# First attention: the first 128 keys as 16-bit halves for both heads; experts' weights split in the second attention

### What does this kernel compute?

```python
# x: [16, 512, 128]; layer 0: 16 heads of 64, causal; layer 1: 16 heads of 8, 8 experts of 256
xn = layernorm(x)
q, k, v = einsum(Q, xn) * sq, einsum(K, xn) * sq, einsum(V, xn) * sv
p = softmax(where(causal, q @ k.T / 64, -inf))
x = x + einsum(W, p @ v) * (sqrt(2) / 16) + (silu(xn @ wg.T) * (xn @ wu.T)) @ wd.T   # hidden 384
xn = layernorm(x)
q, v = rotate(xn @ Wq.T), xn @ Wv.T            # the keys are a fixed table of positions
a = (softmax(q @ k_pos.T * scale) @ v) @ Wo.T + bo
out = x + a + sum(dense_w[:, e] * ((silu(xn @ w_gate[e].T) * (xn @ w_up[e].T)) @ w_down[e].T) for e in range(8))
```

### What does the change do?

In the first attention the block of the first 128 keys (a column of four of the ten 128x128 blocks) is held as 16-bit halves. For head 0 GpSimd casts the normalised probabilities' high half, VectorE subtracts for the low half, and two DMA transposes turn them; TensorE's four turns of that block are left out. For head 1 TensorE turns the block as before, ScalarE copies it out as the high half, and VectorE takes the low half from PSUM. VectorE also makes two halves of the first 128 keys' values. Weighing does the fp32 blocks first and then this block in three 16-bit products. On VectorE, y's low half comes ahead of the probabilities' low half. The experts' weights, split by GpSimd during units 4 to 9 before, come through eight buffers of 128x512 and are split from the end of the first attention on.

The diff, cut to its core:

```diff
@@ -184,6 +188,9 @@
             for u in range(UNITS):
                 at0.move(sp, u)
                 w.load_later(sp, u)
+                if u > 0:
+                    at0.turn_parts(sp, u - 1)
+            at0.turn_parts(sp, UNITS - 1)
             at1.move_queries(sp, 0)
             at1.move_maxima(sp)
             experts.store(sp)
...
@@ -205,7 +212,8 @@
             ffn.tensor_gate_up(pe, 0, 0)
             w.wait_constants(pe)
-            pe.wait_ge(at0.pT_copied, 3 * 2 * UNITS)
+            pe.wait_ge(at0.pT_copied, at0.turns_before(2 * UNITS))
+            pe.wait_ge(at0.first_lo_done, UNITS)
             at1.tensor_maxima(pe, 0, 2)
             ffn.tensor_gate_up(pe, 0, 1)
             at1.tensor_maxima(pe, 2, 4)
...
@@ -277,6 +286,8 @@
             at0.vector_units(dve)
             at0.add(dve, at0.last - 1)
+            at0.values_low(dve, at0.last)
+            at0.first_turned_low(dve, at0.last)
             at1.vector_maxima(dve, range(0, 4))
             ffn.vector_multiply(dve, 0, 0)
             at1.vector_maxima(dve, range(4, 6))
...
@@ -311,12 +322,18 @@
             for g in range(2 * UNITS):
                 if g < 2 * UNITS - 1:
                     at0.normalise(pool, g)
+                if g % 2 == 0:
+                    at0.parts_high(pool, Unit(g // 2))
                 gpsimd_behind(pool, c, g)
+            for _ in range(2):
+                c.pieces.split(pool, next(at1.pieces))
             for k in range(NHID):
                 ffn.gpsimd_gate(pool, 0, k)
             for k in range(NHID):
                 ffn.gpsimd_high(pool, 0, k)
                 ffn.low(pool, 0, k)
+            for _ in range(5):
+                c.pieces.split(pool, next(at1.pieces))
             at1.gpsimd(pool)
             for u in expert_units[:-1]:
...
@@ -350,32 +367,10 @@
     elif g == 7:
         w.low(pool, 7)
         w.split(pool, 8, 10)
-    elif g == 8:
-        w.split_piece(pool, 0)
-        w.piece_high(pool, 1)
...
-        w.split_piece(pool, 11)
+        beside.split_hidden(pool, (g - 11) // 2)
     elif g == 21:
         norm1.newton(pool, 0)
     elif g == 22:
...
@@ -509,17 +477,11 @@
                          ).then_inc(loaded["constants"], 16)
             sp.dma_start(c.rot[:, :, :, :], dram["rot"]).then_inc(loaded["constants"], 16)
             sp.dma_start(c.rank[:, :], dram["rank"]).then_inc(loaded["constants"], 16)
-        elif step < 6:
-            at = slice((step - 2) * E // 4, (step - 1) * E // 4)
-            sp.dma_start(self.moe[:, at, :, :], dram["moe"][:, at, :, :]).then_inc(
-                loaded[f"moe{step - 2}"], 16)
-        elif step < 8:
-            at = slice((step - 6) * E // 2, (step - 5) * E // 2)
-            sp.dma_start(self.moe_down[:, at, :, :], dram["moe_down"][:, at, :, :]).then_inc(
-                loaded[f"moe_down{step - 6}"], 16)
-        elif step < 8 + GH:
-            s = step - 8
+        elif step < 2 + GH:
+            s = step - 2
             sp.dma_start(c.keys[:, s, :, :], dram["keys"][:, s, :, :]).then_inc(loaded["constants"], 16)
+        elif step < 2 + GH + Pieces.SLOTS:
+            c.pieces.load(sp, step - 2 - GH)
     def load_quarter(self, eng, n):
         at = slice(n * self.QUARTER, (n + 1) * self.QUARTER)
...
+class Pieces:
+    SLOTS = 8
+    def __init__(self, nc, c, ctx):
+        def sem(n):
+            return ctx.enter_context(nc.semaphore(f"piece_{n}"))
+        self.c = c
+        self.slot = [ctx.enter_context(nc.sbuf_tensor(f"piece{n}", [P, 2 * FH], F32)) for n in range(self.SLOTS)]
+        self.loaded, self.made, self.split_done = [sem(f"loaded{n}") for n in range(self.SLOTS)], sem("made"), sem("split")
+        moe, down = (c.dram[n].rearrange("p a b d -> p (a b d)") for n in ("moe", "moe_down"))
+        hi_lo = [[t[:, :, :, :].rearrange("p a b d -> p (a b d)") for t in w] for w in (c.moe, c.moe_down)]
+        size = 2 * FH
+        self.pieces = ([(moe[:, e * size:(e + 1) * size], [t[:, e * size:(e + 1) * size] for t in hi_lo[0]])
+                        for e in range(E)] +
+                       [(down[:, e * size:(e + 1) * size], [t[:, e * size:(e + 1) * size] for t in hi_lo[1]])
+                        for e in range(E // 2)])
+    def load(self, sp, n):
+        wait(sp, self.split_done, n - self.SLOTS + 1)
+        sp.dma_start(self.slot[n % self.SLOTS][:, :], self.pieces[n][0]).then_inc(self.loaded[n % self.SLOTS], 16)
+    def split(self, pool, n):
+        src, (hi, lo) = self.slot[n % self.SLOTS][:, :], self.pieces[n][1]
+        pool.wait_ge(self.loaded[n % self.SLOTS], 16 * (n // self.SLOTS + 1))
+        pool.tensor_scalar(hi, src, 1.0, 1.0, ALU.mult, ALU.mult).then_inc(self.made, 1)
+        pool.wait_ge(self.made, n + 1)
+        pool.tensor_tensor(lo, src, hi, ALU.subtract).then_inc(self.split_done, 1)
+    def wait_split(self, eng):
+        eng.wait_ge(self.split_done, len(self.pieces))
 class Norm:
...
@@ -765,11 +771,17 @@
         self.halves = [sb(f"halves{j}", [P, 2, SEQ], F16) for j in range(2)]
         self.query = [sb(f"query{j}", [P, SEQ], F16) for j in range(2)]
         self.key = [sb(f"key{j}", [P, 2, SEQ], F16) for j in range(2)]
-        self.prob = [[sb(f"prob{j}_{i}", [P, (i + 1) * P]) for i in range(NB)] for j in range(2)]
-        self.probT = [[sb(f"probT{j}_{k}", [P, SEQ - k * P]) for k in range(NB)] for j in range(2)]
+        spread = sb("prob0", [P, self.SPREAD * (NB - 1) + SEQ])
+        self.prob = [[spread[:, i * self.SPREAD:i * self.SPREAD + (i + 1) * P] for i in range(NB)],
+                     [sb(f"prob1_{i}", [P, (i + 1) * P])[:, :] for i in range(NB)]]
+        self.first_keys = spread[:, 0:NB * self.SPREAD].rearrange("p (i k) -> p i k", i=NB)[:, :, 0:P]
+        self.parts = [sb(f"parts_{n}", [P, NB, P], F16) for n in ("hi", "lo")]
+        self.firstT = [[sb(f"firstT{j}_{n}", [P, SEQ], F16) for n in ("hi", "lo")] for j in range(2)]
+        self.probT = [[None] + [sb(f"probT{j}_{k}", [P, SEQ - k * P]) for k in range(1, NB)] for j in range(2)]
         self.neg_max, self.total, self.inv_total = (
             [sb(f"{n}{j}", [P, NB]) for j in range(2)] for n in ("neg_max", "total", "inv_total"))
         self.val = sb("val", [P, NB, 2 * DQ])
...
+    def banks_of(self, j):
+        return range(1 - j, len(self.TURNS))
+    def turns_before(self, g):
+        return 5 * (g // 2) + (2 if g % 2 else 0)
+    def nth_turn(self, g, k):
+        return self.turns_before(g) + k - (1 - g % 2) + 1
     def qk_bank(self, unit, j):
...
@@ -869,7 +896,10 @@
         else:
             pe.wait_ge(self.prob_ready, g + 1)
-        wait(pe, self.pT_copied, 3 * (g - 1) + k + 1)
+        if k == 0:
+            wait(pe, self.first_lo_done, unit.number)
+        elif g > 0:
+            pe.wait_ge(self.pT_copied, self.nth_turn(g - 1, k))
         if bank is self.pT_bank[2]:
...
@@ -882,14 +912,23 @@
     def weigh_values(self, pe, unit):
         u = unit.number
-        pe.wait_ge(self.pT_copied, 6 * u + 6)
+        pe.wait_ge(self.pT_copied, self.turns_before(2 * u + 2))
         pe.wait_ge(self.val_copied, u + 1)
         wait(pe, self.z_added, u)
-        for kb in range(NB):
+        for kb in range(1, NB):
             for j in range(2):
-                mm = pe.matmul(self.mix_bank[j * DQ:(j + 1) * DQ, kb * P:SEQ], self.val[:, kb, j * DQ:(j + 1) * DQ],
-                               self.probT[j][kb][:, :], start=kb == 0, stop=kb == NB - 1)
+                pe.matmul(self.mix_bank[j * DQ:(j + 1) * DQ, kb * P:SEQ], self.val[:, kb, j * DQ:(j + 1) * DQ],
+                          self.probT[j][kb][:, :], start=kb == 1, stop=False)
+        pe.wait_ge(self.val_lo_done, u + 1)
+        pe.wait_ge(self.first_lo_done, u + 1)
+        pe.wait_ge(self.parts_turned, 2 * 16 * (u + 1))
+        for at in (slice(0, P), slice(P, SEQ)):
+            for n, (v, p) in enumerate(HALVES):
+                for j in range(2):
+                    mm = pe.matmul(self.mix_bank[j * DQ:(j + 1) * DQ, at], self.first_val[v][:, j * DQ:(j + 1) * DQ],
+                                   self.firstT[j][p][:, at], start=False, stop=at.start > 0 and n == 2)
         mm.then_inc(self.y_ready, 1)
     def project_out(self, pe, unit):
...
@@ -918,7 +957,7 @@
             if exists(unit - 2):
                 self.project_out(pe, unit - 2)
             if exists(unit - 1):
-                for k in range(len(self.TURNS)):
+                for k in self.banks_of(1):
                     self.turn(pe, unit - 1, 1, k)
             if exists(unit + 1):
                 self.project_qk(pe, unit + 1, 1)
...
@@ -964,10 +1003,13 @@
     def exponentials(self, act, unit, j, k):
         g = 2 * unit.number + j
-        wait(act, self.pT_ready, 3 * (g - 1))
+        if g > 1:
+            act.wait_ge(self.pT_ready, self.turns_before(g - 1))
+        if j == 0:
+            wait(act, self.part_lo_done, unit.number)
         act.wait_ge(self.max_done, 3 * g + k + 1)
         for i in self.SHARE[k]:
```

(88 more changed lines are left out.)

### What does the profiler show before the change?

How to read it: one execution, slowest core, us unless ns; L and a number is a source line. 1 busy time by engine, 2 the same in 40 slices (tenths; PEclk the granted TensorE clock), 3 DMA queues, 4 the chain that set the end, 5 groups by cost and what they waited for, 6 DMA issues and landing times.

```text
span 378.0 us, 8200 instructions; the slowest of 8 cores (374.2 to 378.0 us)
## 1 busy us (share of the span) xinstructions
PE 353.6 (94%) x2802; PEld 201.3 (53%) x2802; DVE 261.8 (69%) x722; ACT 273.3 (72%) x626; POOL 207.0 (55%) x316
## 2 busy tenths in 40 slices
PE   6879999999999999998978998999999999999995
PEld 6536666566666666666635433223324236666663
DVE  1687666665664767665597988889998416666665
ACT  2489999898897998998745675666775765566562
POOL 5569878888899585689380436230000005656551
PEclk9899999999999999999999999999999999999999
DMA  4856554444444343234000002211111000001000
GB/s 57 197 168 141 130 133 117 127 118 124 103 113 111 77 110 81 60 85 97 3 1 2 2 14 30 56 29 16 29 16 29 16 0 2 1 2 29 2 1 29
DMA packets 26138, 23.20 MB, mean 61 GB/s; under 512 B 13680, under 2 KB 20080, under 8 KB 26096
## 3 DMA queue, kind: packets, MB, share of 16 engines
q1 hardware_dynamic: 25952, 22.40, 24.7%
q10 hardware_dynamic: 144, 0.26, 0.8%
HBM read 7.71 MB, written 0.52 MB: 22 GB/s over the span
## 4 chain that ended last, share of the span: by engine, by line
PE 68%; DVE 14%; ACT 9%; DMA 4%; issue 2%; POOL 2%; SPq 0%; DVEq 0%; ACTq 0%
PE psum L1155 11%; PE psum L879 8%; PE psum L891 8%; PE psum L1681 6%; DVE at_neg_max L1882 6%; PE psum L1651 6%; PE psum L1166 5%; PE psum L860 5%; PE psum L1668 4%; ACT at_probT L981 4%; ACT at_prob L970 3%; PE psum L826 3%; PE psum L840 3%; DMA at_qmT<-packed_max 3%; PE psum L904 2%
## 5 line engine op out<-in xcount | busy, mean ns | idle before, releaser
L1882 DVE TENSOR_REDUCE at_neg_max<-psum 128x1 f32<-128x512 f32 x128 | 83.1, 685 | 13.0 <-PE psum L1651 12.7
L1835 ACT ACTIVATE at_probT<-psum 128x1024 f32<-128x1024 f32 x64 | 63.0, 1022 | 30.7 <-PE psum L1668 30.4
L1054 DVE CUSTOM_DVE_ANT_0 psum<-psum,causal 128x512 f32<-128x512 f32 (+3 forms) x128 | 59.0, 523 | 31.4 <-PE psum L860 31.4
L1068 POOL TENSOR_SCALAR at_prob<-at_prob,at_inv_total 128x128 f32<-128x128 f32 (+1 forms) x124 | 63.6, 532 | 28.8 <-DVE at_inv_total L1061 28.8
L970 ACT ACTIVATE at_prob<-psum,at_neg_max 128x512 f32<-128x512 f32 (+3 forms) x128 | 66.8, 545 | 11.3 <-DVE at_neg_max L1054 11.3
L1222 POOL TENSOR_TENSOR hidden_lo<-product,hidden_hi 128x512 f16<-128x512 f32 x33 | 37.6, 1156 | 38.3 <-ACT hidden_hi L1211 38.0
L1651 PE MATMUL psum<-keys,qT 128*128 128x512 f16 x128 | 45.3, 383 | 5.5 <-DVE at_neg_max L1882 4.1
L981 ACT ACTIVATE at_probT<-psum 128x512 f32<-128x512 f32 (+3 forms) x128 | 45.7, 455 | 0.5
L879 PE MATMUL psum<-ident,at_prob 128*128 128x128 f32 x320 | 41.2, 276 | 2.4 <-POOL at_prob L1068 2.4
L860 PE MATMUL psum<-at_key,at_query 128*128 128x128 f16 (+7 forms) x256 | 40.8, 299 | 0.3 <-ACT at_prob L970 0.2
L1668 PE MATMUL psum<-at_qmT,keys 128*128 128x512 f16 x128 | 37.8, 380 | 2.0 <-DMA at_qmT<-packed_max 1.4
(11 more groups left out here) (239 smaller groups left out, 774.7 us busy)
## 6 DMA issues: line engine op xcount, KB each, us to landing
at_key<-at_halves SPq DMA_DIRECT2D x60, 128.0 KB, 2.4
at_query<-at_halves SPq DMA_DIRECT2D x60, 64.0 KB, 2.0
loaded_moe<-in_moe SPq DMA_DIRECT2D x4, 512.0 KB, 4.4
loaded_moe_down<-in_moe_down SPq DMA_DIRECT2D x2, 512.0 KB, 3.8
keys<-in_keys SPq DMA_DIRECT2D x4, 256.0 KB, 3.3
loaded_qk<-in_qk SPq DMA_DIRECT2D x3, 256.0 KB, 10.7
loaded_v<-in_v SPq DMA_DIRECT2D x1, 512.0 KB, 5.4
loaded_w<-in_w SPq DMA_DIRECT2D x1, 512.0 KB, 10.7
```

What stands on the lines that cost most here:

```text
L1054: op = dve.tensor_tensor_reduce(out=self.place[i], in0=self.place[i], in1=mask, scale=-1.0, scalar=-MASKED, op0=ALU.add, op1=ALU.min, accu ...
L1068: op = eng.tensor_scalar(prob, prob, self.inv_total[j][:, i:i + 1], 1.0, ALU.mult, ALU.mult)
L1835: act.activation(self.probT[group % 2][:, s, 2 * half:2 * half + 2, :].rearrange("p k t -> p (k t)"), self.s_bank[half], ACT.Exp, scale=RO ...
L1882: dve.tensor_reduce(self.neg_max[group % 2][:, t, s:s + 1], self.max_bank[n % 2], AX_X, ALU.max, negate=True).then_inc(self.max_done, 1)
```

### How fast was the old version?

| what | value |
|---|---|
| time, 3 runs | 379.48 us median, 377.67 lowest |
| profiled execution | 379.78 us; span of its slowest core 378.0 us, of all cores 374.2 to 378.0 us |
| busy over the span | TensorE 353.6 us (94%), ScalarE 273.3 (72%), VectorE 261.8 (69%), GpSimd 207.0 (55%) |
| 100 to 170 us (first attention) | TensorE 68.9 of 70 us, ScalarE 62.6, GpSimd 53.6, VectorE 47.2 |
| 190 to 220 us (second attention begins) | TensorE 24.7 of 30 us, VectorE 27.0, ScalarE 16.8, GpSimd 12.4 |
| 220 to 300 us (second attention) | TensorE 76.5 of 80 us, VectorE 67.9, ScalarE 52.7, GpSimd 16.4 |
| chain that ended last | TensorE 68%, VectorE 14%, ScalarE 9%, DMA 4%, GpSimd 2% |

### Did it help?

The edit cost 4.1% of the run time.

The changed kernel takes 393.85 us (median of 4 runs, 393.19 to 395.87) against 378.87 us of the kernel before (median of 3, 377.67 to 379.48; with a fourth execution of 427.44 us, which is left out, it is 379.18): ratio 1.041, 95% interval 1.038 to 1.045, so 15.0 us slower.

A forecast was written before the change was run, and what follows sets the result against it. TensorE was taken as nearly full, with a ring of other engines only about 0.35 us shorter per plain unit. Sum: 379.5 + 1 (units) + 4.5 (handover) + 0 (splits) = 385 us, range 376 to 393.

The forecast's parts named there:

- TensorE's saving: First attention, per unit: 0.52 us of turns and 0.2 us of weighing removed; 11 us over 16 units if TensorE alone set the pace.
- The ring: Plain first-attention unit: scores, maxima, exponentials, y's halves, values product; 1.1 us added on VectorE, unit longer by 0.15 to 0.2 us.
- Units with feed-forward work on TensorE give back a little: First attention: units where TensorE also does feed-forward work were to get slightly shorter; no size of its own given.
- +1 us over all units: First attention: net lengthening over its 16 units, plain units growing and those with feed-forward work giving back a little.
- move to a GpSimd with room, 0: Experts' weight splits, moved on GpSimd: claimed to cost nothing, 0 us.
- The handover's queries, +4.5 us: Start of second attention: queries' four transposes stand behind the last unit's low part, landing near 190; first score waits, +4.5 us.

### Why was the prediction wrong?

The direction was right, the size was not: 385 us was forecast (376 to 393), 393.85 us measured, 15.0 us above the 378.87 us of the kernel before.

The main cause. The 16-bit halves took some 0.5 us a unit off TensorE, but put 1.04 us of VectorE's work onto a ring of dependences (scores, VectorE's maxima, ScalarE's exponentials, y's two halves, the values product, the next scores) that was only 0.35 us shorter than TensorE's unit. So TensorE waited for VectorE's low half of y, 6.3 us over the units of the slowest core against 0.2 us before, and what it saved did not reach the time: a plain unit took 9.94 us, before 9.86 us. Around this, waits grew in other units and above all where the first attention hands over to the second: 9.1 us before, 17.3 us after. Of the 15.0 us, 5.9 lie in the units, 8.2 in the handover and 1.3 in the second attention. In the handover of the slowest core TensorE waited 4.79 us for y's low half (0.54 us before) and 1.99 us for the queries, and did the products between the two in 6.3 us (3.7 us before), as the granted clock had fallen from 1.0 to 0.80 and 0.68. With the experts' weights moved and the halves left out, the kernel took 381.4 us, 2.0 us more than the kernel before, so the halves, with what they do to the moved splits, make some 13 us.

- TensorE's saving, 0.52 us of turns and 0.2 us of weighing a unit: nearly right. The turns took 0.44 us less and the weighing 0.19 us less; in the one unit that nothing else held, 0.48 us reached the time (11.97 to 11.49 us).
- The ring, with 1.1 us of new VectorE work ahead of the second head's maxima: right in its mechanism (1.04 us of work), and forecast at 0.15 to 0.2 us a plain unit. Of the five units that took 9.86 us before, two grew by 0.08 us and the others by 0.19, 0.27 and 0.84 us; in the last, VectorE has the statistics of a norm besides. With the work done in the first unit only, plain units fell to 9.5 us and that one to 9.7 us: the work holds back 0.4 us of the one and 1.0 us of the other.
- "Units with feed-forward work on TensorE give back a little", and +1 us over all units: this step failed, with +5.9 us measured. One unit gave back 0.48 us, but the three with the feed-forward gate became 0.7 us longer each, since GpSimd's cast of the probabilities' high half (0.62 us) went ahead of the gate on which the product, its PSUM bank and then TensorE's turns wait. With the cast behind the gate they took 11.2 to 11.6 us and 10.6 us, before 11.3 and 10.6 us. The first three units together grew by 2.3 us, most of it in the second (10.5 to 12.3 us on the slowest core); there TensorE waited 2.31 us for GpSimd's normalisation (1.54 us before), 0.78 us for y's low half and 0.46 us for a transfer. No run made these units shorter, and their cause stays open.
- The experts' splits "move to a GpSimd with room, 0": this step failed too. GpSimd had room, but its first two splits ran beside VectorE's last normalisation and stretched it from 1.27 to 3.44 us. With the splits held back until it had ended, it took 1.27 us, and the handover was 2.1 us shorter.
- The handover's queries, +4.5 us, as all that the handover adds: this step failed as well. The queries held the first scores of the second attention until 17.3 us behind the last scores of the first (forecast: 13.9 us), but TensorE came to them only after 15.3 us, where it had come after 9.1 us before, so that the wait was 1.99 us and the other 6.2 us were not in the sum. With the queries' transposes ahead of the last unit's, the handover was 1.4 to 2.1 us shorter. The sum laid the queries alone beside the old end of the last unit; this end itself had moved, by the ring's additions, the stretched normalisation and TensorE at its lower clock.

The Trainium skill, in SBUF — State Buffer, section "Who interferes with whom", says that VectorE and GpSimd share one pair of ports, that a tensor_scalar of VectorE can run in a mode that uses it, and that whoever comes second then waits for the whole instruction of the other. The trace agrees: the same four tensor_scalar took 3.44 us beside the splits and 1.27 us away from them, and three of the four ended 0.15 to 0.28 us behind the end of the GpSimd operation that was running as they began.

With these three orders mended at once (the cast behind the gate, the splits behind the normalisation, the queries' transposes first) the kernel took 387.9 us. The 8.6 us that stay (some 4.5 in the units, 2.9 of them in the first three, and 3.8 in the handover) were not split further by runs; with the additions of VectorE left out of the changed kernel after the first unit, the units were 1.4 to 3.1 us and the handover 1.9 us shorter, so the additions are part of them.

### What carries over to other kernels?

Before work is taken off the busiest engine, measure the second longest ring of dependences as well: the gain is bounded by the distance between the two, and work moved onto the ring uses up that distance first and then makes each round longer. In an engine's queue a short new operation is priced by what stands behind it, and a handover between stages by the time at which the waiting engine itself will come, after all that the change does to the last unit. An engine with idle time is no free place if it shares something with the engine that is on the path.

### What did the runs show of the hardware?

- VectorE and GpSimd slowed each other in both directions: VectorE's normalisation 1.27 to 3.44 us; its cast of 128x128 values 0.20 us in one unit and 0.65 us in another, where a GpSimd operation of 2.74 us had still been running; GpSimd's normalisation of 128x384 1.02 to 1.09 us in the five cases that VectorE's subtraction for the probabilities' low half overlapped, 0.58 us in the other 26 and in the kernel before.
- A wait of TensorE of 1.95 us was followed by the lower clock on one core and not on another, in the same execution and by the same program; it cost 1.6 us there.
- A DMA transpose of 128x512 in 16 bits mostly held SP's queue for 1.2 to 1.3 us, a plain transfer of the heads' halves for 0.5 to 0.6 us; single ones took up to 1.9 and 2.2 us.
